# Two cross-partition maxima moved from GpSimd to TensorE and VectorE

## Chip, core and metric

The kernel runs on one NeuronCore of a Trainium2 chip. The metric is the device time of one execution in microseconds (us). A core has a matrix engine (TensorE, PE in the profile, with PEld for its weight loads), a vector engine (VectorE, DVE), an activation engine (ScalarE, ACT), a general engine (GpSimd, POOL) and SyncE (SP), which here issues most DMAs. Each engine works through its own queue in order; engines wait for each other by semaphores.

## The reference

The input `x` has the shape (16, 256, 64). A depthwise convolution of five taps and stride 2, a group norm and a leaky slope give `h` of (16, 128, 64). An attention layer over pooled hash buckets is added to it, and then a feed-forward layer with one shared and eight private experts, of which each token uses two:

```
h = tok(x, w, b, gamma, beta, alpha)
h = h + attn(layernorm(h), rotations, norm1, q_w, kv_w, norm2, fc1, fc2)
h = h + ffn(layernorm(h), Wr, W1s, b1s, W2s, b2s, W1p, b1p, W2p, b2p)

shared = gelu(x @ W1s + b1s) @ W2s + b2s
mask   = top-2 of softmax(x @ Wr), renormalised
priv_e = gelu(x @ W1p[e] + b1p[e]) @ W2p[e] + b2p[e]
out    = shared + sum_e priv_e * mask_e
```

The weights that the change is about are the query weight, the hash rotations, `fc1`, the router `Wr`, `W1s` and `W1p`.

## The kernel before

**Tiling.** The 16 sequences are worked through in four groups of four (512 tokens, `g` 0 to 3). A group goes through the stages of the table `STAGE` (convolution and norm, hashing, pooling, scores, softmax, values, `fc1`, `fc2`, the final norm), then through `route` and `spread` (the two best experts and their weights), and then through 18 chunks of hidden features: `up` (two matrix products a chunk and a GELU), `down` (the product back), `sum` and `fold`. The work of the later groups is laid between the chunks of the earlier ones.

**Scaled weights in two halves.** Products with the six weight segments run in float16. Each segment is multiplied by a power of two, `w_scale`, that comes from its largest absolute value, and split into a high part `w_hi` and a remainder `w_lo`; a product is the sum of both. The scale of a segment must be the same on all 128 partitions, so its maximum is taken first along each partition (DVE, `maxima`, line 746, result `w_amax`, 128 partitions by 6 columns) and then over the partitions. The second step is one instruction on POOL, `partition_all_reduce` (line 582): once for the four segments of the *head* (query, rotations, `fc1`, router) and once for the two of the *rest* (`W1s`, `W1p`). DVE turns the result `w_max` into `w_pow`, `w_inv` and `w_scale` (`scales`, line 752, a chain of four small instructions). ScalarE writes the high parts (`high_parts`, line 611). The low parts of the head are DVE's (`low_parts`, line 762), those of the rest POOL's, in four pieces (line 594).

**What waits for the scales.** The first transposes of normalised activations on the TensorE (stage 5 of group 0, line 1099) wait for the low parts of the head; the very first `up` waits for the last low part of the rest (line 1053). ScalarE's high parts and its copies of the weights' constants wait for `w_scale`.

**Order.** A planner, `schedule()` (line 183), runs once when the program is built. It holds a list of turns: those of `STAGE` for each group, those of `PREP` (line 85) for the weights, and the rest, each with an engine, an estimated length and the turns that it follows. At each step it takes, from the turns whose predecessors are placed, the one with the lowest score (earliest start, less an urgency from `URGENT`, less 3.381 times the length of the longest path behind it) and puts it next in its engine's queue. The queues so found are fixed in the program. In the idle times that the planner sees on the TensorE before the first `up`, it puts filler products (line 1211) into a bank that is otherwise not in use then, for 60% of the idle time. The planner counts 0.5 us for each partition reduction.

In `PREP`, `act 0` makes the weights ready in SBUF, `dve 0` and `dve 3` take the maxima along the partitions, `pool 0` and `pool 3` those over them, `dve 1` and `dve 4` the scales, `act 1` and `act 4` the high parts, `dve 2` the low parts of the head, `act 5` scales the rest in place, and `pool 5` to `8` are the low parts of the rest. `pe 0` makes small products of the biases.

**Names.** `vv` is a variance plus epsilon and `rr` its inverse root, made on POOL by a power (line 534). `xhat`, `yhat` and `xf` are the three normalised activations, `xs` their two float16 halves. `yc` is the centred convolution output and, after lines 877 and 880, the affine group norm. `rmax`, `req` and `oh` are steps of the one-hot hash buckets, `gve` the variance of a group norm.

Of the kernel before, what the change touches and what calls it, by code (L numbers as in the profile page):

```python
# [25 lines left out]
ALU = mybir.AluOpType  # L26
ACT = mybir.ActivationFunctionType
AX = mybir.AxisListType.X

P = 128  # L30
C = 64
# [52 lines left out]

PREP = [("act", 0, 2.1, [("stage", "act", 1)]), ("dve", 0, 0.7, ["act0"]), ("pool", 0, 0.5, ["dve0"]), ("pe", 0, 0.8, ["act0"]),
        ("dve", 1, 0.6, ["pool0"]), ("act", 1, 2.0, ["dve1", "pe0"]), ("dve", 2, 0.7, ["act1"]),
        ("dve", 3, 1.4, ["dve2"]), ("pool", 3, 0.5, ["dve3"]), ("dve", 4, 0.6, ["pool3"]), ("act", 4, 2.4, ["dve4"]),
        ("act", 5, 2.4, ["act4"])] + [("pool", 5 + k, 1.25, ["act5"] if k == 0 else [f"pool{4 + k}"]) for k in range(4)]


URGENT = {("conv", "pool", 0): 28, ("fold", "dve", 0): -6.4, ("fold", "pe", 0): -4.6, ("prep", "act", 4): -2.1,
          ("prep", "dve", 0): 14.8, ("prep", "dve", 3): -2.2, ("prep", "pe", 0): 1.2, ("prep", "pool", 0): 2.6,
          ("prep", "pool", 3): -1.1, ("prep", "pool", 5): -0.7, ("prep", "pool", 6): 2.2, ("prep", "pool", 7): 6.5,
          ("route", "act", 1): -4.2, ("route", "dve", 0): -3.1, ("route", "dve", 2): -0.3, ("route", "dve", 3): -8.3,
# [206 lines left out]
def build(nc, xp, stem_d, early_d, scan_d, late_d, out):  # L301
# [6 lines left out]
    with ctx:  # L308
# [20 lines left out]
        ones_mean = sb("ones_mean", [P, P])  # L329
        ones_row = sb("ones_row", [1, P])  # L330
        nhalf = sb("nhalf", [P, 8])
        x_taps = sb("x_taps", [P, GROUPS, GB, TAPS * C])
# [5 lines left out]
        w_amax = sb("w_amax", [P, 6])  # L338
        w_max = sb("w_max", [P, 6])
        w_some = sb("w_some", [P, 6])  # L340
# [77 lines left out]
        def bank(name, shape):  # L418
# [11 lines left out]
            augmented x_in0 x_in1 x_in2 x_in3 stem_in early_in scan_in late_in static pool_step prep_step  # L430
            gb1 misc_ps rot_wall wall brot_half consts16 amax_head amax_rest wmax_head wmax_rest scale_head scale_rest
            hi_head hi_rest scaled_rest lo_head lo_rest last_tap conv0 conv_rest
# [70 lines left out]
        def _(pool):  # L503
            chain = Chain(pool, s["pool_step"])


            for ap, value in [(ones_mean[:, :], 1.0 / (T * C)), (nhalf[:, :], -0.5), (ones_row[:, :], 1.0),
                              (vaug[:, :], 0.0), (kaug[:, :], 0.0)] + [(qT(k)[C:C + 1, :], 1.0) for k in range(2)] + [
                                  d for g in range(GROUPS) for d in ((xhat(g)[:, :, C:C + 1], 1.0), (pooled(g)[:, C + 1:C + 2], 1.0))]:
                chain.link(pool.memset(ap, value))  # L510
# [67 lines left out]

            def maxima(lo, hi, ready, done):

                pool.wait_ge(s[ready], 1)
                pool.partition_all_reduce(w_max[:, lo:hi], w_amax[:, lo:hi], P, bass.bass_isa.ReduceOp.max).then_inc(s[done], 1)

            def prep(_, k):
                if k == 0:
                    maxima(0, HEAD, "amax_head", "wmax_head")
                elif k == 3:
                    maxima(HEAD, 6, "amax_rest", "wmax_rest")
                elif k >= 5:

                    n = (1 + E) * FF // 4
                    at = (k - 5) * n
                    pool.wait_ge(s["scaled_rest"], 1)
                    pool.tensor_tensor(w_lo[:, W1S + at:W1S + at + n], late[:, LATE["w1s"] + at:LATE["w1s"] + at + n],
                                       w_hi[:, W1S + at:W1S + at + n], ALU.subtract).then_inc(s["lo_rest"], 1)
# [145 lines left out]
        def _(dve):  # L741
# [4 lines left out]
            def maxima(lo, hi, done):  # L746
# [3 lines left out]
                ins.then_inc(s[done], 1)  # L750

            def scales(lo, hi, ready, done):

                dve.wait_ge(s[ready], 1)
                pchain.link(dve.tensor_scalar(w_some[:, lo:hi], w_max[:, lo:hi], TINY, None, ALU.max))
                pchain.link(dve.tensor_scalar(w_pow[:, lo:hi].bitcast(U32), w_some[:, lo:hi].bitcast(U32), 0x7F800000, None,
                                            ALU.bitwise_and))
                pchain.link(dve.tensor_scalar(w_inv[:, lo:hi], w_pow[:, lo:hi], 1.0 / FULL, None, ALU.mult))
                dve.reciprocal(w_scale[:, lo:hi], w_inv[:, lo:hi]).then_inc(s[done], 1)
                dve.wait_ge(s[done], 1)  # L760
# [212 lines left out]
            def prep(_, k):  # L973
# [3 lines left out]
                elif k == 1:  # L977
                    scales(0, HEAD, "wmax_head", "scale_head")
                    dve.tensor_scalar(inv_q[:, :], w_inv[:, 0:1], 8.0 ** -0.5, None, ALU.mult)
                    dve.tensor_scalar(inv_r[:, :], w_inv[:, 3:4], 0.5, None, ALU.mult)  # L980
                elif k == 2:
                    low_parts(0, HEAD, "hi_head", "lo_head")
                elif k == 3:
                    dve.wait_ge(s["scan_in"], 16)
                    maxima(HEAD, 6, "amax_rest")
                elif k == 4:
                    scales(HEAD, 6, "wmax_rest", "scale_rest")
# [8 lines left out]
        def _(pe):  # L996
# [200 lines left out]
            def prep(_, k):  # L1197


# [69 lines left out]
```

## Time and profile before

| what | value |
|---|---|
| runs | 210.1, 211.7 and 213.46 us, median 211.7 |
| span of the profiled execution | 211.9 us (its time is not given apart from the span) |
| TensorE busy | 170.3 us, 80% |
| DVE busy | 131.6 us, 62% |
| ACT busy | 108.8 us, 51% |
| POOL busy | 89.6 us, 42% |
| mean granted TensorE clock | 0.887 of full speed |

The span is the time from the first to the last instruction. Busy shares are means over the whole span; the kernel has a first part of some 100 us in which the engines take turns and a second in which the TensorE is nearly always at work, so the rows below are read by stage. "Issue" as the releaser of an idle time means that the profile shows nothing that the engine waited for. The granted clock is given as a share of 2.4 GHz.

### The profile page before, as it was taken

Reading aid. Unit: us, or ns where it says so; the run is one execution under the profiler, and the core shown is the slowest. Engines: PE = TensorE matmul, PEld = TensorE weight load, DVE = VectorE, ACT = ScalarE, POOL = GpSimd, SP = SyncE. Lnnn points to the kernel's source line nnn. Section 1 sums busy time; section 2 is a strip of 40 time slices with the busy share of each in tenths; the row PEclk is TensorE's granted clock in tenths of the full one; section 3 lists DMA queues with packets and bytes.
Section 4 is the critical chain, followed back from the end, with each engine's and each line's share of the span. In section 5 each row is a group of like instructions: output and inputs, shape, how many; then the busy total and the mean of one; then the engine's idle time right before and its main releaser. Section 6 shows DMA issues by size and latency. Waiting matters only on the chain.

```text
span 211.9 us, 3007 instructions
## 1 busy us (share of the span) xinstructions
PE 170.3 (80%) x946; PEld 100.6 (47%) x946; DVE 131.6 (62%) x436; ACT 108.8 (51%) x178; POOL 89.6 (42%) x118
## 2 busy tenths in 40 slices
PE   1689400999881528899999999999999999999971
PEld 1579300789760516797357543357532352232210
DVE  0759107458954089669789779848589627643541
ACT  2050030310644009446986966887957765777450
POOL 5785006664320296934451354520175301820242
PEclk9999955556999757559999999999999999999996
DMA  6994000000000000000000000000000100001001
GB/s 180 422 391 147 0 0 2 0 3 0 2 3 2 0 0 0 0 0 5 0 0 3 0 0 3 7 19 0 3 0 0 26 0 3 0 2 25 3 0 25
DMA packets 4815, 6.75 MB, mean 32 GB/s; under 512 B 2240, under 2 KB 4288, under 8 KB 4672
## 3 DMA queue, kind: packets, MB, share of 16 engines
q1 hardware_dynamic: 4656, 6.23, 8.1%
q10 hardware_dynamic: 144, 0.33, 0.8%
q8 instruction: 8, 0.13, 0.2%
q14 instruction: 7, 0.06, 0.1%
HBM read 6.04 MB, written 0.52 MB: 31 GB/s over the span
## 4 chain that ended last, share of the span: by engine, by line
PE 64%; issue 13%; DVE 10%; POOL 7%; DMA 3%; ACT 1%; POOLq 1%; ACTq 0%; DVEq 0%
PE Y L1078 16%; PE H L1012 9%; PE H L1013 7%; PE H L1214 6%; PE Tb L1189 4%; PE S L1148 4%; DMA x_taps<-in_xp_dram 3%; PE Tb L1169 3%; PE S L1044 2%; PE Ub L1138 2%; PE S L1012 2%; PE Ub L1020 2%; POOL prod L523 2%; POOL rr L534 2%; PE S L1013 1%
## 5 line engine op out<-in xcount | busy, mean ns | idle before, releaser
L630 ACT ACTIVATE g_ring<-H,early,w_inv 128x512 f32<-128x512 f32 x72 | 54.1, 775 | 23.9 <-PE H L1013 15.1
L1078 PE MATMUL Y<-g_ring,late 128*64 128x512 f32 x144 | 38.3, 616 | 0.0
L1214 PE MATMUL H<-ones_mean 128*128 128x128 f32 x172 | 34.5, 368 | 4.3 <-POOLq L511 4.3
L534 POOL TENSOR_TENSOR rr<-vv,nhalf 128x4 f32<-128x4 f32 x16 | 16.6, 1040 | 45.2 <-DVE vv L966 28.5
L1214 PEld LDWEIGHTS H<-ones_mean 128*128 128x128 f32 x172 | 31.3, 273 | 5.6 <-POOLq L511 4.3
L547 POOL TENSOR_TENSOR zsum<-zsum,zt 128x512 f32<-128x512 f32 x16 | 20.4, 1272 | 19.3 <-DVE zt L845 19.0
L1012 PE MATMUL H<-xT,w_hi 128*128 128x512 f16 x72 | 27.6, 384 | 0.3 <-ACT g_ring L630 0.3
L1013 PE MATMUL H<-xT,w_lo 128*128 128x512 f16 x72 | 27.3, 379 | 0.0
L621 ACT ACTIVATE xT<-Ub 128x512 f16<-128x512 f16 x12 | 7.1, 593 | 21.6 <-PE Ub L1020 21.5
L1012 PEld LDWEIGHTS H<-xT,w_hi 128*128 128x128 f16 x72 | 7.4, 103 | 21.2 <-issue 17.0
L1020 PE MATMUL Ub<-ident,xs 128*128 128x128 f16 x48 | 5.0, 232 | 14.5 <-DVE w_lo L766 13.6
L845 DVE SCALAR_TENSOR_TENSOR zt<-Y,early,mbc 128x512 f32<-128x512 f32 x16 | 12.0, 751 | 6.4 <-PE Y L1078 5.6
L838 DVE COPY mbc<-S 128x512 f32<-128x512 f32 x16 | 11.0, 687 | 7.9 <-PE S L1044 7.9
L520 POOL TENSOR_TENSOR prod<-x_taps,stem 128x256 f32<-128x256 f32 x15 | 11.2, 745 | 7.8 <-issue 7.0
L1078 PEld LDWEIGHTS Y<-g_ring,late 128*64 128x64 f32 x144 | 7.3, 135 | 14.4 <-issue 11.6
L1020 PEld LDWEIGHTS Ub<-ident,xs 128*128 128x128 f16 x48 | 3.6, 105 | 16.9 <-issue 14.7
L1148 PE MATMUL S<-kbd,qT 65*128 65x256 f32 x32 | 10.0, 454 | 1.6 <-issue 1.6
L661 ACT ACTIVATE sexp<-sexp 128x512 f32<-128x512 f32 x8 | 4.9, 628 | 12.2 <-DVE sexp L935 12.2
L1189 PEld LDWEIGHTS Tb<-late,fg 128*128 128x128 f32 x64 | 9.4, 227 | 1.1 <-issue 0.8
L796 DVE TENSOR_SCALAR yhat<-r,mv,rr 128x64 f32<-128x64 f32 x16 | 6.3, 455 | 5.2 <-POOL rr L534 5.2
L1189 PE MATMUL Tb<-late,fg 128*128 128x64 f32 x64 | 9.3, 309 | 0.0
L1148 PEld LDWEIGHTS S<-kbd,qT 65*128 65x128 f32 x32 | 6.8, 224 | 4.7 <-issue 3.4
(169 smaller groups left out, 302.5 us busy)
## 6 DMA issues: line engine op xcount, KB each, us to landing
x_taps<-in_xp_dram SPq DMA_DIRECT2D x4, 640.0 KB, 10.3
late<-in_late_dram SPq DMA_DIRECT2D x1, 1792.0 KB, 12.4
early<-in_early_dram SPq DMA_DIRECT2D x1, 647.0 KB, 8.2
scan<-in_scan_dram SPq DMA_DIRECT2D x1, 576.0 KB, 9.0
out_dram<-ot SPq DMA_DIRECT2D x4, 128.0 KB, 1.9
stem<-in_stem_dram ACTq DMA_DIRECT2D x1, 320.0 KB, 4.3
```

The lines of the kernel that those rows point to most:

```text
L520: chain.link(pool.tensor_tensor(prod[:, :, tap], x_taps[:, g, :, tap], bc(CW[:, tap], 1, [P, GB, C]), ALU.mult))
L534: pool.tensor_tensor(out_ap, in_ap, exponent, ALU.pow).then_inc(s[done], 1)
L547: pool.tensor_tensor(zsum(g)[:, :], zsum(g)[:, :], zt[:, j % 2, :], ALU.add).then_inc(s["zadd"], 1)
L630: act.activation(g_ring[:, n % 4, :], H[:, n % 2, :], ACT.Gelu, bias=early[:, col:col + 1], scale=w_inv[:, 4:5] if shared else w_inv[:, 5: ...
L845: dve.scalar_tensor_tensor(zt[:, j % 2, :], Y[:, (j + 1) % 2, :], early[:, EARLY["b2p"] + j:EARLY["b2p"] + j + 1], mbc[:, j, :], ALU.add, ...
L1012: pe.matmul(out_ap, w_hi[:, at:at + n], rhs, start=True, stop=False)
L1013: return pe.matmul(out_ap, w_lo[:, at:at + n], rhs, start=False, stop=True)
L1020: ins = pe.transpose(U16[:, P * b:P * b + P], xs[:, b, :, :].rearrange("p k c -> p (k c)"), ident16[:, :])
L1078: ins = pe.matmul(Y[C * half:C * half + C, bank_, :], w, g_ring[:, (CHUNKS * g + n) % 4, :], start=opens, stop=(k == 0 or not opens), skip ...
L1148: ins = pe.matmul(S[:, b // 2, 256 * (b % 2):256 * (b % 2) + 256], qT(g)[:, P * b:P * b + P], kbd(g)[:, b, :, :].rearrange("p h m -> p (h ...
L1189: ins = pe.matmul(Tb[:, C * b:C * b + C], fg(g)[:, c, P * b:P * b + P], fc2w[:, c, :], start=(c == 0), stop=(c == 1))
L1214: pe.matmul(H[:, 0, 0:P], ones_mean[:, :], ones_mean[:, :], start=True, stop=True)
```

## The change

The reduction over the partitions is made by other engines. For the head and for the rest, in this order:

- the TensorE transposes the columns of `w_amax`, so that each of them becomes a row of 128 numbers on one partition, in the second bank of `H` (columns 0 to 127);
- DVE takes the maximum along each row (`w_top`) and writes a small diagonal matrix (`w_diag`): the unit matrix times that maximum;
- the TensorE multiplies a matrix of ones (`ones4`, 4 by 128) with the diagonal, so that every partition gets all maxima, in columns 128 and on of the same bank;
- `scales` reads them there instead of from `w_max`.

`PREP` gets the turns `pe 1`, `dve 6`, `pe 2` for the head and `pe 3`, `dve 7`, `pe 4` for the rest in place of `pool 0` and `pool 3`, each with an urgency of 2.6. Some other estimated lengths change: `dve 1` from 0.6 to 0.8, `dve 2` from 0.7 to 2.5, `dve 4` from 0.6 to 0.7. The planner runs again with them, so that the order of other turns may change too. One memset for `ones4` is added on POOL at the start.

```diff
-PREP = [("act", 0, 2.1, [("stage", "act", 1)]), ("dve", 0, 0.7, ["act0"]), ("pool", 0, 0.5, ["dve0"]), ("pe", 0, 0.8, ["act0"]),
-        ("dve", 1, 0.6, ["pool0"]), ("act", 1, 2.0, ["dve1", "pe0"]), ("dve", 2, 0.7, ["act1"]),
-        ("dve", 3, 1.4, ["dve2"]), ("pool", 3, 0.5, ["dve3"]), ("dve", 4, 0.6, ["pool3"]), ("act", 4, 2.4, ["dve4"]),
+PREP = [("act", 0, 2.1, [("stage", "act", 1)]), ("dve", 0, 0.7, ["act0"]), ("pe", 0, 0.8, ["act0"]),
+        ("pe", 1, 0.3, ["dve0"]), ("dve", 6, 0.4, ["pe1"]), ("pe", 2, 0.3, ["dve6"]),
+        ("dve", 1, 0.8, ["pe2"]), ("act", 1, 2.0, ["dve1", "pe0"]), ("dve", 2, 2.5, ["act1"]),
+        ("dve", 3, 1.4, ["dve2"]), ("pe", 3, 0.3, ["dve3"]), ("dve", 7, 0.4, ["pe3"]), ("pe", 4, 0.3, ["dve7"]),
+        ("dve", 4, 0.7, ["pe4"]), ("act", 4, 2.4, ["dve4"]),
...
-            def maxima(lo, hi, ready, done):
-
-                pool.wait_ge(s[ready], 1)
-                pool.partition_all_reduce(w_max[:, lo:hi], w_amax[:, lo:hi], P, bass.bass_isa.ReduceOp.max).then_inc(s[done], 1)
-
             def prep(_, k):
-                if k == 0:
-                    maxima(0, HEAD, "amax_head", "wmax_head")
-                elif k == 3:
-                    maxima(HEAD, 6, "amax_rest", "wmax_rest")
-                elif k >= 5:
+                if k >= 5:
...
+            def diagonal(part, n):
+
+                rest = int(part == "rest")
+                dve.wait_ge(s[f"amaxt_{part}"], 1)
+                dve.tensor_reduce(w_top[0:n, rest:rest + 1], H[0:n, 1, 0:P], AX, ALU.max).then_inc(s[f"top_{part}"], 1)
+                dve.wait_ge(s[f"top_{part}"], 1)
+                dve.tensor_scalar(w_diag[0:n, rest, 0:n], early[0:n, EARLY["ident"]:EARLY["ident"] + n], w_top[0:n, rest:rest + 1],
+                                  None, ALU.mult).then_inc(s[f"diag_{part}"], 1)
...
-                pchain.link(dve.tensor_scalar(w_some[:, lo:hi], w_max[:, lo:hi], TINY, None, ALU.max))
+                pchain.link(dve.tensor_scalar(w_some[:, lo:hi], H[:, 1, P:P + hi - lo], TINY, None, ALU.max))
...
             def prep(_, k):
-
+                part, lo, hi = ("head", 0, HEAD) if k < 3 else ("rest", HEAD, 6)
+                if k in (1, 3):
+                    if k == 3:
+                        pe.wait_ge(s["scale_head"], 1)
+                    pe.wait_ge(s[f"amax_{part}"], 1)
+                    pe.transpose(H[0:hi - lo, 1, 0:P], w_amax[:, lo:hi], ident).then_inc(s[f"amaxt_{part}"], 1)
+                    return
+                if k in (2, 4):
+                    pe.wait_ge(s[f"diag_{part}"], 1)
+                    n = hi - lo
+                    pe.matmul(H[:, 1, P:P + n], ones4[0:n, :], w_diag[0:n, k // 4, 0:n], start=True, stop=True).then_inc(
+                        s[f"wmax_{part}"], 1)
+                    return
```

## Rows read from the trace of the kernel before

**Rows 1.** The page, chain that ended last, share of the span by engine.
```profile
PE 64%; issue 13%; DVE 10%; POOL 7%; DMA 3%; ACT 1%; POOLq 1%; ACTq 0%; DVEq 0%
```

**Rows 2.** Stages: us; PE, PEld, DVE, ACT, POOL busy; PEclk, DMA share, GB/s.
```profile
32.16:59.60 27.44, 21.48 (x127) 18.80 (x127) 19.69 (x55) 6.65 (x13) 15.30 (x20) 0.65 0.01 2
59.60:72.70 13.10, 7.20 (x52) 5.99 (x52) 4.33 (x22) 3.59 (x4) 0.37 (x1) 0.87 0.00 1
72.70:101.60 28.90, 21.50 (x118) 17.77 (x119) 22.26 (x67) 14.85 (x21) 20.04 (x23) 0.70 0.00 1
101.60:211.90 110.30, 103.86 (x569) 42.88 (x568) 72.72 (x259) 77.18 (x117) 39.35 (x43) 0.98 0.02 6
```

**Rows 3.** Order of time, 18 to 37 us: start, duration, instruction, idle before.
```profile
21.09 0.16 DVE L889 TENSOR_SCALAR vv<-mv 128x4 f32<-128x4 f32 x1
24.87 0.39 POOL L582 PARTITION_ALL_REDUCE w_max<-w_amax  x1 [5.68 <-issue]
25.29 0.17 DVE L755 TENSOR_SCALAR w_some<-w_max 128x4 f32<-128x4 f32 x1 [4.03 <-POOL w_max L582]
...
26.98 0.29 ACT L616 ACTIVATE w_hi<-early,w_scale 128x8 f16<-128x8 f32 x1
...
32.16 1.05 POOL L534 TENSOR_TENSOR rr<-vv,nhalf 128x4 f32<-128x4 f32 x1 [6.90 <-issue]
...
34.47 1.78 DVE L766 SCALAR_TENSOR_TENSOR w_lo<-wall,w_scale,w_hi 128x64 f16<-128x64 f32 x3
...
36.96 0.59 PE L1020 MATMUL Ub<-ident,xs 128*128 128x128 f16 x4 [13.61 <-DVE w_lo L766]
```

**Rows 4.** Order of time, 57 to 75 us.
```profile
58.56 0.36 DVE L943 RECIPROCAL rden<-Tb 128x32 f32<-128x32 f32 x1 [0.45 <-PE Tb L1169]
...
60.93 0.17 DVE L952 TENSOR_SCALAR vv<-mv 128x4 f32<-128x4 f32 x1
61.01 0.41 DVE L866 TENSOR_TENSOR yc<-y_all,Ub 128x256 f32<-128x256 f32 x1
...
65.33 0.37 POOL L582 PARTITION_ALL_REDUCE w_max<-w_amax  x1 [5.83 <-issue]
65.73 0.17 DVE L755 TENSOR_SCALAR w_some<-w_max 128x2 f32<-128x2 f32 x1 [4.31 <-POOL w_max L582]
...
66.54 0.29 DVE L899 TENSOR_REDUCE rmax<-Tb 128x16 f32<-128x128 f32 x1
...
69.28 0.16 DVE L872 TENSOR_SCALAR gve<-Tb 128x4 f32<-128x4 f32 x1 [0.82 <-PE Tb L1097]
72.71 0.71 POOL L520 TENSOR_TENSOR prod<-x_taps,stem 128x256 f32<-128x256 f32 x1 [7.01 <-issue]
...
74.60 2.34 DVE L796 TENSOR_SCALAR yhat<-r,mv,rr 128x64 f32<-128x64 f32 x4 [5.17 <-POOL rr L534]
```

**Rows 5.** DMA queues, 19 to 32.5 us.
```profile
DMA packets 0, 0.00 MB, mean 0 GB/s; under 512 B 0, under 2 KB 0, under 8 KB 0
```

**Rows 6.** Order of time, 13 to 18 us.
```profile
13.55 0.43 PE L1097 MATMUL Tb<-sqs,ones_mean 128*128 128x4 f32 x2
...
13.84 1.63 PE L1214 MATMUL H<-ones_mean 128*128 128x128 f32 x6
...
14.64 0.15 DVE L749 TENSOR_REDUCE w_amax<-early 128x1 f32<-128x8 f32 x1
...
15.39 2.34 DVE L877 SCALAR_TENSOR_TENSOR yc<-yc,grstd,stem 128x64 f32<-128x64 f32 x4 [0.60 <-POOL grstd L534]
...
17.40 5.95 PE L1214 MATMUL H<-ones_mean 128*128 128x128 f32 x38
```

**Rows 7.** Order of time, 44 to 45 us, a transpose on the TensorE.
```profile
44.76 0.40 PE L1131 MATMUL Tb<-early,pooled 128*66 128x128 f32 x1
```

**Rows 8.** Order of time, 6 to 7 us, POOL.
```profile
6.71 1.77 POOL L601 TENSOR_TENSOR y_all<-x_taps,stem 128x256 f32<-128x256 f32 x1 [2.51 <-DMA x_taps<-in_xp_dram]
```

**Rows 9.** Busy time in 2 us stretches: one in the first gap, columns as above.
```profile
28.00:30.00 2.00, 0.00 (x0) 0.00 (x0) 0.00 (x0) 0.61 (x4) 0.00 (x0) 0.50 0.00 0
```

More of the change, by code:

```diff
@@ L83 @@
          ("route", 0, "T", "dve", 0), ("route", 3, "U", "dve", 3)] + [("spread", j, f"S{j % 2}", "dve", j) for j in range(PAIRS)]
-PREP = [("act", 0, 2.1, [("stage", "act", 1)]), ("dve", 0, 0.7, ["act0"]), ("pool", 0, 0.5, ["dve0"]), ("pe", 0, 0.8, ["act0"]),
-        ("dve", 1, 0.6, ["pool0"]), ("act", 1, 2.0, ["dve1", "pe0"]), ("dve", 2, 0.7, ["act1"]),
-        ("dve", 3, 1.4, ["dve2"]), ("pool", 3, 0.5, ["dve3"]), ("dve", 4, 0.6, ["pool3"]), ("act", 4, 2.4, ["dve4"]),
+PREP = [("act", 0, 2.1, [("stage", "act", 1)]), ("dve", 0, 0.7, ["act0"]), ("pe", 0, 0.8, ["act0"]),
[4 rows of a table added]
         ("act", 5, 2.4, ["act4"])] + [("pool", 5 + k, 1.25, ["act5"] if k == 0 else [f"pool{4 + k}"]) for k in range(4)]
 URGENT = {("conv", "pool", 0): 28, ("fold", "dve", 0): -6.4, ("fold", "pe", 0): -4.6, ("prep", "act", 4): -2.1,
-          ("prep", "dve", 0): 14.8, ("prep", "dve", 3): -2.2, ("prep", "pe", 0): 1.2, ("prep", "pool", 0): 2.6,
-          ("prep", "pool", 3): -1.1, ("prep", "pool", 5): -0.7, ("prep", "pool", 6): 2.2, ("prep", "pool", 7): 6.5,
+          ("prep", "dve", 0): 14.8, ("prep", "dve", 3): -2.2, ("prep", "pe", 0): 1.2, ("prep", "pe", 1): 2.6,
+          ("prep", "pe", 2): 2.6, ("prep", "pe", 3): 2.6, ("prep", "pe", 4): 2.6, ("prep", "dve", 6): 2.6, ("prep", "dve", 7): 2.6,
+          ("prep", "pool", 5): -0.7, ("prep", "pool", 6): 2.2, ("prep", "pool", 7): 6.5,
           ("route", "act", 1): -4.2, ("route", "dve", 0): -3.1, ("route", "dve", 2): -0.3, ("route", "dve", 3): -8.3,
@@ L330, in build @@
         ones_row = sb("ones_row", [1, P])
+        ones4 = sb("ones4", [4, P])
         nhalf = sb("nhalf", [P, 8])
@@ L338, in build @@
         w_amax = sb("w_amax", [P, 6])
-        w_max = sb("w_max", [P, 6])
+        w_top = sb("w_top", [4, 2])
+        w_diag = sb("w_diag", [4, 2, 4])
         w_some = sb("w_some", [P, 6])
@@ L430, in build @@
             augmented x_in0 x_in1 x_in2 x_in3 stem_in early_in scan_in late_in static pool_step prep_step
-            gb1 misc_ps rot_wall wall brot_half consts16 amax_head amax_rest wmax_head wmax_rest scale_head scale_rest
+            gb1 misc_ps rot_wall wall brot_half consts16 amax_head amax_rest amaxt_head amaxt_rest top_head top_rest diag_head diag_rest wmax_head wmax_rest scale_head scale_rest
             hi_head hi_rest scaled_rest lo_head lo_rest last_tap conv0 conv_rest
@@ L504, in _ @@
             chain = Chain(pool, s["pool_step"])
-            for ap, value in [(ones_mean[:, :], 1.0 / (T * C)), (nhalf[:, :], -0.5), (ones_row[:, :], 1.0),
+            for ap, value in [(ones_mean[:, :], 1.0 / (T * C)), (nhalf[:, :], -0.5), (ones_row[:, :], 1.0), (ones4[:, :], 1.0),
                               (vaug[:, :], 0.0), (kaug[:, :], 0.0)] + [(qT(k)[C:C + 1, :], 1.0) for k in range(2)] + [
@@ L980, in prep @@
                     dve.tensor_scalar(inv_r[:, :], w_inv[:, 3:4], 0.5, None, ALU.mult)
+                elif k == 6:
+                    diagonal("head", HEAD)
+                elif k == 7:
+                    diagonal("rest", 6 - HEAD)
                 elif k == 2:
```

## The prediction

> **What bounds the kernel now.** I read the chain of waits first, then the table of busy time by stage, then the instructions in order of time around the two reductions.
>
> The chain of waits gives 64% of the span to the TensorE and 13% to "issue", time in which an engine waited for nothing that the profile shows [rows 1]. The table by stage tells where each lies [rows 2]: from 101.6 us to the end the TensorE is busy for 103.86 of 110.30 us, at a granted clock of 0.98. That stretch is bound by the TensorE, and the change puts nothing into it. Before it, engines wait for each other, and what shortens the critical path there moves the last 110 us forward as a whole.
>
> The order of time shows where "issue" lies. GpSimd (POOL) has done its convolution piece by 19.19 us. The partition reduction starts at 24.87 with 5.68 us of idle time ahead of it that nothing released, though its input, the row maxima, had been there since 14.79 [rows 3, 6]. It takes 0.39 us. The next POOL instruction, the inverse root `rr` of group 0, starts at 32.16 after 6.90 us of the same idle, while its input `vv` was written by 21.25 [rows 3]. The second reduction repeats this: 5.83 us ahead of it, 0.37 us of work, 7.01 us behind it [rows 4]. Together 25.4 us, all four beside the only instruction of its kind. No DMA packet moves in the first of these stretches [rows 5], so neither data nor code fetched by a DMA queue explains the wait. The Trainium skill has a rule for the first half of it (GPSIMD Engine Reference, Instruction dispatch): the first call of a freshly loaded routine pays about 6 us without an instruction in the profile. The 5.68 and 5.83 us agree; by that rule alone, 12 of the 25.4 us would leave with the reductions, and the 6.90 and 7.01 us behind them are this trace's own.
>
> **The change part by part.**
>
> First reduction, removed. POOL has `rr` free when `vv` is there, 21.25 us, instead of 32.16: up to 10.9 us.
>
> What comes in its place: a transpose on the TensorE, a row maximum and a small diagonal on VectorE (DVE), a product on the TensorE, then the scales as before. The nearest rows: the 128x66 transpose took 0.40 us [rows 7]; a reduction over 128 PSUM elements a partition took 0.29 (`rmax` [rows 4]); a small DVE scalar operation 0.17 (`w_some` [rows 3]); a product with four columns 0.43 [rows 6]. With about 0.05 us from engine to engine, some 1.5 us instead of 0.39.
>
> Where it lies: the planner gives the two new DVE steps an urgency of 2.6 and a long rank, since all of the first group's products hang on them, so I expect the diagonal ahead of the group-0 affine step `yc` in DVE's queue. DVE then waits for the TensorE. The row maxima are there at 14.79 us; the TensorE is through with three fillers at 15.47 us (six rows of 1.63 us, two to a filler) and may have up to three more put ahead, 0.8 us [rows 6]. The transpose, maximum and diagonal end 1.0 us after that, at 16.5 to 17.3, and `yc`, which began at 15.39, is held by 1.1 to 1.9 us; if the planner puts the diagonal behind it, by nothing. I take 1.2. Queued behind that wait on DVE are the whole affine step and its statistics; `vv` comes at 22.45 instead of 21.25, POOL's `rr` (1.05 us) is done at 23.55. From there the old path holds: 3.75 us from the end of `rr` (33.21), over `xhat` and DVE's low parts, to the TensorE's transposes (36.96) [rows 3]. So these start at 27.3 instead of 36.96: **9.7 us**, with ends 9.0 and 10.9. The scales (0.8 us by the second set, 65.73 to 66.54 [rows 4]) fit on DVE beside `rr`, and ScalarE's high parts end 1.98 us after the scales begin (27.27 less 25.29), at 24.4, before DVE turns to the low parts at 24.8 (1.26 us after `rr`, as 34.47 is after 33.21 [rows 3]). Without that cover they would cost up to 1.0 us.
>
> Second reduction, removed. `vv` of the second norm is written by 61.10 us, its use `yhat` starts at 74.60 [rows 4]. In between DVE's queue holds `yc` of a later group (0.41), the scales (0.8 us) and the one-hot work up to `gve` (66.54 to 69.44, 2.9 us, with a wait for the TensorE of 0.82 in it). Back to back that reaches `yhat` at 61.10 + 0.41 + 0.8 + 2.9 + 0.1 = 65.3, by when `rr` is long done (one `prod` of 0.71 us and 1.05 of its own). That gives 9.3 us; late next is DVE's queue, no longer POOL. The second diagonal is charged against it: DVE waits for a transpose that stands behind the TensorE's value products, about where it has 0.45 us of idle before `rden` anyway [rows 4]. The price lies between 0 and 0.40 + 0.29 + 0.17 + 0.1 = 1.0 us; I take 1.0, as the planner ranks it ahead of `rden`. **8.3 us**.
>
> The clock. In the 13.6 us that the TensorE stood still before 36.96, its granted clock fell to 0.50, which is 1.2 of 2.4 GHz [rows 3, 9], and the stretches 32.16 to 59.60 and 72.70 to 101.60 ran at 0.65 and 0.70 [rows 2]. After the change its fillers, which ended at 23.35 [rows 6] and are pushed back some 2 us by the two new products, end about 2 us before the transposes; so I expect the first stretch mostly at 2.4 GHz. Bounds of what this returns: nothing below, and above it the busy time lost, 21.48 x 0.35 + 21.50 x 0.30 = 7.5 + 6.5 = 14 us. Not all of it is on the path; I take **3 us**, some half of the first stretch's loss, and nothing of the second's.
>
> Costed at nothing: one more small memset at the start, as POOL then waits 2.51 us for the first input [rows 8]; the TensorE's order around its fillers. No DMA is issued by what moves, and SP's queue is not touched; POOL's queue only loses two turns.
>
> The sum: 9.7 + 8.3 + 3 = 21.0 us. Made against the span of 211.9 that leaves 190.9; the median of the runs, 211.7, stands 0.2 below that span, so what lies around it is under a run's scatter. **191 us.**
>
> **The rivals.**
>
> *The clock comes back in both stretches.* For it: nearly all of the TensorE's standstill hangs on the two gaps. Against: the second stretch has short waits of its own, and its clock may fall at them as before. With 8 to 10 us instead of 3, about 185 us. Chance 0.15.
>
> *The second gap was cover.* Its 13.1 us also held 3.59 us of ScalarE's work and 7.20 us of the TensorE's [rows 2]; if POOL's convolution pieces or the weights' low parts are late next, the second gap gives little. 9.7 + 1 leaves 201 us. Against it: DVE itself stood idle for 5.17 us at the gap's end until POOL's `rr` came [rows 4]. Chance 0.12.
>
> *The gaps don't belong to the reduction* but to POOL at these two places, and stay. Then only prices remain: 1.2 + 1.0 us of waits on DVE less 0.8 us of reductions. That is 212 to 214 us, no change. Against it: four gaps beside two instructions, and no packet of code in the first [rows 5]. Chance 0.03. The same time would follow from the Trainium skill's table of engines (GPSIMD Engine Reference, Engine selection), which sends a reduction along the partitions to GPSIMD: instruction against instruction, 0.38 us against 1.5, the trace agrees, but the gaps around it decide.
>
> *Slower: the long stretch loses its clock.* The new order could let the TensorE enter its 110 us stretch with waits that halve its clock, as after the first gap [rows 9]. Each us at 1.2 GHz does half a us of work; the 18 us of the two gaps are eaten after 36 us at the low clock, and from some 44 us on it would be slower by over 2%, 216 us and more. Against it: 0.98 over 110 us, with 94% of it busy [rows 2]. Chance 0.03.
>
> **How the numbers follow.** My forecast has 0.67, with its own range from 187 (no waits on DVE, the clock a little better) to 196 (no clock gain, both waits at their upper ends). The range over the cases, 183 to 201, takes in the clock rival and the cover rival and leaves out the last two. A difference of 2%, some 4 us, is about what this measurement can tell from no change (three runs span 210.1 to 213.46). Faster: forecast, clock and cover, 0.94. Within 2%: 0.03. Slower: 0.03.
>
> **What would show it.** In the changed kernel's profile: no POOL idle over 2 us released by "issue" before `rr` of group 0 and of the second norm; the first transposes of `xs` near 27 us, `yhat` of group 0 some 20 us earlier than 74.6; a wait of DVE for the TensorE of about 1 us before each row maximum; a granted clock near 1.0 from 27 to 50 us. The long stretch must keep its 110 us. If a 6 us gap remains on POOL, or the first transposes come after 31 us, the prediction is wrong in its first step; if they come on time and the total doesn't, in the second or in the clock.

## The result and the profile after

The changed kernel takes 191.18 us (median of four runs, 190.20 to 191.92), beside 212.58 for the kernel before; the ratio is 0.903, with a 95% interval of 0.893 to 0.913. The forecast was 191, with a range of 183 to 201. Some executions of one and the same kernel take 1.5% longer and more at a lower granted clock; the ratios in this document leave these out, the medians don't. The profiled execution took 190.52 us at a span of 188.7, so 1.8 us lie around the span.

The page of the changed kernel, chain that ended last, share of the span by engine:

```profile
PE 71%; DVE 15%; ACT 4%; DMA 3%; issue 3%; POOL 1%; POOLq 1%; ACTq 0%; DVEq 0%
```

"Issue" has 3% of the chain where it had 13% [rows 1].

To see where the 23.2 us between the two profiled spans (211.9 and 188.7) went, both kernels are cut at the same four events: the first transposes of `xs` of group 0, its scores, its `yhat`, and the first product of the experts. Each row is one stretch: its length, busy time of PE, PEld, DVE, ACT and POOL with the number of instructions, the granted clock, DMA share and GB/s. The kernel before:

```profile
0.00:36.96 36.96, 16.30 (x84) 15.21 (x85) 16.26 (x45) 6.57 (x24) 17.74 (x37) 0.87 0.45 164
36.96:51.38 14.42, 14.42 (x76) 12.51 (x76) 9.05 (x31) 2.38 (x4) 9.29 (x12) 0.51 0.00 1
51.38:74.60 23.22, 14.26 (x104) 12.25 (x102) 11.29 (x37) 7.86 (x13) 4.97 (x8) 0.93 0.01 1
74.60:99.36 24.76, 19.26 (x101) 16.75 (x102) 20.30 (x55) 12.62 (x19) 17.39 (x20) 0.66 0.00 1
99.36:211.90 112.54, 106.10 (x586) 43.90 (x585) 74.69 (x271) 79.41 (x119) 40.19 (x43) 0.98 0.02 6
```

The changed kernel:

```profile
0.00:25.99 25.99, 16.90 (x100) 16.07 (x101) 15.63 (x47) 6.58 (x24) 17.45 (x37) 0.87 0.63 233
25.99:39.41 13.42, 13.06 (x75) 11.20 (x76) 9.61 (x31) 2.38 (x4) 9.25 (x12) 0.62 0.00 0
39.41:55.12 15.71, 12.69 (x101) 10.72 (x102) 12.08 (x39) 7.75 (x13) 6.49 (x8) 1.00 0.01 2
55.12:76.25 21.13, 17.30 (x114) 15.75 (x114) 18.40 (x56) 12.62 (x19) 15.42 (x18) 0.84 0.00 1
76.25:188.70 112.45, 105.98 (x586) 43.91 (x585) 74.69 (x271) 79.41 (x119) 40.15 (x43) 0.99 0.02 6
```

| stretch | before | after | less by | forecast |
|---|---|---|---|---|
| to the first transposes | 36.96 | 25.99 | 10.97 | 9.7 |
| to the scores | 14.42 | 13.42 | 1.00 | 3 (the clock) |
| to `yhat` | 23.22 | 15.71 | 7.51 | 8.3 |
| to the experts' first product | 24.76 | 21.13 | 3.63 | 0 |
| to the end | 112.54 | 112.45 | 0.09 | 0 |

The long last stretch is the same to 0.1 us, with the same number of TensorE instructions (586): what was won ahead of it moved it forward whole.

**The first reduction's place.** Order of time in the changed kernel (start, duration, instruction, idle time before it with its releaser), in answer to [rows 3, 6]:

```profile
14.49 0.15 DVE L877 TENSOR_SCALAR gve<-Tb 128x4 f32<-128x4 f32 x1
15.10 1.03 POOL L539 TENSOR_TENSOR grstd<-gve,nhalf 128x4 f32<-128x4 f32 x1
...
15.38 0.27 PE L1212 MATMUL H<-early,w_amax 128*4 128x128 f32 x1
...
15.69 0.28 DVE L752 TENSOR_REDUCE w_top<-H 4x1 f32<-4x128 f32 x1 [1.04 <-PE H L1212]
16.00 0.22 DVE L754 TENSOR_SCALAR w_diag<-early,w_top 4x4 f32<-4x4 f32 x1
...
16.16 1.79 DVE L882 SCALAR_TENSOR_TENSOR yc<-yc,grstd,stem 128x64 f32<-128x64 f32 x4
...
16.27 0.38 PE L1217 MATMUL H<-w_diag,ones 4*128 4x4 f32 x2 [0.40 <-DVE w_diag L754]
...
18.86 0.43 DVE L886 SCALAR_TENSOR_TENSOR ysq<-yc,stem 128x256 f32<-128x256 f32 x1
...
20.92 0.16 DVE L894 TENSOR_SCALAR vv<-mv 128x4 f32<-128x4 f32 x1
...
21.22 1.02 POOL L539 TENSOR_TENSOR rr<-vv,nhalf 128x4 f32<-128x4 f32 x1 [2.67 <-DVE vv L894]
...
25.99 0.38 PE L1029 MATMUL Ub<-ident,xs 128*128 128x128 f16 x4 [1.37 <-DVE w_lo L771]
```

POOL's `rr` starts 0.14 us after `vv`, with no "issue" ahead of it. The new chain, from the transpose at 15.38 to the end of the product at 16.65, takes 1.27 us: 0.27 for the transpose, 0.28 for the row maximum, 0.22 for the diagonal, 0.38 for the product, and the hops. DVE idles 1.04 us for the transpose. But `yc` could not have begun much earlier: the planner also put `gve` behind the row maxima (14.49 instead of 14.02), and `grstd`, which `yc` needs, ended at 16.13. The diagonal ended at 16.22. Between `yc` and `vv`, the step `ysq` is shorter than in the kernel before (0.43 us instead of 0.84):

```profile
18.63 0.84 DVE L881 SCALAR_TENSOR_TENSOR ysq<-yc,stem 128x256 f32<-128x256 f32 x1
```

**The second reduction's place**, in answer to [rows 4]:

```profile
44.58 1.98 PE L1178 MATMUL Tb<-vbd,eT 128*128 128x72 f32 x16
...
47.71 0.27 PE L1212 MATMUL H<-early,w_amax 128*2 128x128 f32 x1
...
48.02 0.28 DVE L752 TENSOR_REDUCE w_top<-H 2x1 f32<-2x128 f32 x1 [1.86 <-PE H L1212]
...
48.47 0.34 DVE L948 RECIPROCAL rden<-Tb 128x32 f32<-128x32 f32 x1
...
50.82 0.17 DVE L957 TENSOR_SCALAR vv<-mv 128x4 f32<-128x4 f32 x1
...
51.13 1.01 POOL L539 TENSOR_TENSOR rr<-vv,nhalf 128x4 f32<-128x4 f32 x1 [1.99 <-DVE vv L957]
...
55.04 0.16 DVE L877 TENSOR_SCALAR gve<-Tb 128x4 f32<-128x4 f32 x1 [0.54 <-PE Tb L1106]
55.12 0.97 DVE L801 TENSOR_SCALAR yhat<-r,mv,rr 128x64 f32<-128x64 f32 x4
```

No POOL instruction is released by "issue" here either; `yhat` follows `gve` at once. But the second transpose has not started before 47.71, though the value products ended at 46.56, and DVE, with nothing ahead of `rden` but this diagonal, waits: `rden` starts 1.91 us after the value products, where it started 0.03 us after them before (56.55 + 1.98 = 58.53 and 58.56).

**The clock.** Stretches of 2 us of the changed kernel, columns as above:

```profile
24.00:26.00 2.00, 0.63 (x7) 0.46 (x6) 2.00 (x4) 0.30 (x3) 1.84 (x4) 1.00 0.01 4
...
30.00:32.00 2.00, 2.00 (x16) 1.60 (x16) 0.80 (x5) 0.00 (x0) 0.00 (x0) 0.50 0.00 0
...
62.00:64.00 2.00, 0.00 (x0) 0.00 (x0) 1.93 (x10) 1.98 (x2) 1.06 (x2) 1.00 0.00 0
...
66.00:68.00 2.00, 2.00 (x12) 2.00 (x11) 1.93 (x3) 0.63 (x2) 2.00 (x3) 0.50 0.00 0
```

The granted clock was 1.00 at 24 to 26 us, but fell to 0.50 at about 28.4 us and stayed there up to 38.7, with the TensorE busy in the whole stretch from 30 to 32 us by the records. It was 0.50 again from 66 us, behind two microseconds without a single product.

### The profile page after: what moved, and what is told of

It is laid out like the page before. It is cut to its first block, busy times and chain, and to the rows that moved or that the text cites. A ratio compares the mean times of both kernels' runs of the same rounds, so it can differ in the third digit from the quotient of the medians.

```text
span 188.7 us, 3050 instructions
## 1 busy us (share of the span) xinstructions
PE 165.9 (88%) x970; PEld 97.6 (52%) x970; DVE 130.4 (69%) x440; ACT 108.7 (58%) x178; POOL 88.8 (47%) x117
## 4 chain that ended last, share of the span: by engine, by line
PE 71%; DVE 15%; ACT 4%; DMA 3%; issue 3%; POOL 1%; POOLq 1%; ACTq 0%; DVEq 0%
PE Y L1087 18%; PE H L1021 10%; PE H L1022 8%; PE H L1235 6%; PE Tb L1198 5%; PE Tb L1178 4%; PE S L1157 4%; DMA x_taps<-in_xp_dram 3%; PE S L1053 3%; PE S L1166 2%; PE Ub L1029 2%; PE Ub L1147 2%; DVE yhat L801 1%; ACT xT L617 1%; PE S L1021 1%
## 5 line engine op out<-in xcount | busy, mean ns | idle before, releaser
L1235 PE MATMUL H<-ones_mean 128*128 128x128 f32 x190 | 34.0, 339 | 4.6 <-POOLq L516 4.6
L1157 PE MATMUL S<-kbd,qT 65*128 65x256 f32 x32 | 8.2, 388 | 2.9 <-issue 2.8
L643 ACT ACTIVATE ysq<-yc 128x256 f32<-128x256 f32 x4 | 1.7, 415 | 14.5 <-DVE yc L871 14.5
L1178 PEld LDWEIGHTS Tb<-vbd,eT 128*128 128x128 f32 x64 | 8.6, 210 | 0.8 <-issue 0.5
L1178 PE MATMUL Tb<-vbd,eT 128*128 128x72 f32 x64 | 8.9, 291 | 0.0
L1157 PEld LDWEIGHTS S<-kbd,qT 65*128 65x128 f32 x32 | 5.7, 189 | 5.8 <-issue 4.9
```

The lines of the kernel that those rows point to most:

```text
L1157: ins = pe.matmul(S[:, b // 2, 256 * (b % 2):256 * (b % 2) + 256], qT(g)[:, P * b:P * b + P], kbd(g)[:, b, :, :].rearrange("p h m -> p (h ...
L1178: ins = pe.matmul(Tb[:, P * b:P * b + C + HEADS], eT(g)[:, 2 * b + half, :], vbd(g)[:, b, half, :], start=(half == 0), stop=(half == 1))
L1235: pe.matmul(H[:, 0, 0:P], ones_mean[:, :], ones_mean[:, :], start=True, stop=True)
```

## The experiments

**1 and 2. One reduction put back, its result unused.** In each, the changed kernel gets one partition reduction back into POOL's queue, at the place of the head's or of the rest's; nothing waits for its result.

```diff
+                if k == 0:      # second kernel: k == 3, amax_rest, columns HEAD:6
+                    pool.wait_ge(s["amax_head"], 1)
+                    chain.link(pool.partition_all_reduce(w_idle[:, 0:HEAD], w_amax[:, 0:HEAD], P, bass.bass_isa.ReduceOp.max))
...
+ORDER["pool"].insert(ORDER["pool"].index(("conv", 1, 8)) + 1, ("prep", 0, 0))   # second: behind ("conv", 3, 2), ("prep", 0, 3)
```

> The changed kernel, with one partition reduction put back into GpSimd's queue at the head's old place (behind the last convolution piece of group 1, ahead of the inverse root of group 0); its result goes to a buffer that nothing reads. Theory, the stall belongs to the reduction and costs what of it lies on the path: two idle times of 5.5 to 7 us around 0.4 us of work come back, the inverse root starts near 32 us instead of 21.2, and of the 11 us about all is lost: 202 us, 200 to 204. Rival, the stalls belonged to the place in GpSimd's program or to the old order: no gap, 191 us. Second rival, DVE's wait for the result was what cost, not GpSimd's own standstill: the gap comes back but the time stays under 196 us.

> The changed kernel, with one partition reduction put back at the rest's old place in GpSimd's queue (between the third and the fourth convolution piece of group 3); its result goes to a buffer that nothing reads. Theory: a stall of 12 to 13 us comes back there, the second norm's inverse root is late by about 10 us, and the time is 200 us, 197 to 203. Rival, the second stall was cover for other work (the cover rival of the prediction): 192 to 195 us. Rival, no stall: 191 us.

Measured: 202.94 us with the head's (ratio to the kernel before 0.969, interval 0.957 to 0.981) and 202.61 with the rest's (0.964, 0.952 to 0.977). Order of time with the head's:

```profile
24.26 0.39 POOL L589 PARTITION_ALL_REDUCE w_idle<-w_amax  x1 [5.56 <-issue]
...
31.45 1.05 POOL L541 TENSOR_TENSOR rr<-vv,nhalf 128x4 f32<-128x4 f32 x1 [6.80 <-issue]
```

and with the rest's:

```profile
51.94 0.17 DVE L962 TENSOR_SCALAR vv<-mv 128x4 f32<-128x4 f32 x1
...
54.27 0.37 POOL L589 PARTITION_ALL_REDUCE w_idle<-w_amax  x1 [5.62 <-issue]
...
61.56 1.51 POOL L527 TENSOR_TENSOR prod<-x_taps,stem 128x256 f32<-128x256 f32 x2 [6.91 <-issue]
...
64.25 1.93 DVE L806 TENSOR_SCALAR yhat<-r,mv,rr 128x64 f32<-128x64 f32 x4 [8.48 <-POOL rr L541]
```

Each brings back its pair of idle times (5.56 and 6.80, 5.62 and 6.91 us) and some 11.5 us of time: 11.8 and 11.4 over 191.18. Nothing reads the results, so it is not the wait for the maxima that costs, but POOL standing still ahead of `rr`. In the second, `vv` is ready at 52.11 and `yhat` starts at 64.25. The two prices add up to 23.2 us, of the size of the whole gain (21.4 us of median), so that little is left for the new order of the other turns. The rivals that the gaps stay, and that the second one was cover, are out.

**3. Two reductions in a row.**

```diff
                 pool.wait_ge(s[ready], 1)
+                chain.link(pool.partition_all_reduce(w_idle[:, lo:hi], w_amax[:, lo:hi], P, bass.bass_isa.ReduceOp.max))
                 pool.partition_all_reduce(w_max[:, lo:hi], w_amax[:, lo:hi], P, bass.bass_isa.ReduceOp.max).then_inc(s[done], 1)
```

> The kernel before, with each of its two partition reductions issued twice in a row, the first of each pair into a buffer that nothing reads. Theory, the idle time is paid for the change of GpSimd's routine, once on the way there and once on the way back: the second of a pair starts within 0.5 us of the first, and the time is that of before plus about 1 us, 213 to 215 us. Rival, each call pays it: 5.7 us or more between the two of a pair and 223 us or more.

Measured: 213.48 us in one run, beside a median of 212.48 for the kernel before; a single time can't tell 1 us, so the trace decides. Order of time:

```profile
24.13 0.39 POOL L583 PARTITION_ALL_REDUCE w_idle<-w_amax  x1 [5.55 <-issue]
24.62 0.37 POOL L584 PARTITION_ALL_REDUCE w_max<-w_amax  x1
...
32.03 1.05 POOL L535 TENSOR_TENSOR rr<-vv,nhalf 128x4 f32<-128x4 f32 x1 [7.04 <-issue]
```

The second of the pair starts 0.10 us after the first ends, and the way back costs 7.04 us as before (the second pair: 0.10 us apart, 6.80 us behind it). So the idle time is paid once for the change of what POOL runs, in each direction, and not for each call. The Trainium skill's rule (GPSIMD Engine Reference, Instruction dispatch) puts about 6 us on the first call of a freshly loaded routine; the traces agree with 5.55 to 5.84 us on the way there, and show 6.77 to 7.04 on the way back as well.

**4. The planner's lengths alone.** The kernel before with the change's lengths for DVE, and nothing else.

```diff
-        ("dve", 1, 0.6, ["pool0"]), ("act", 1, 2.0, ["dve1", "pe0"]), ("dve", 2, 0.7, ["act1"]),
+        ("dve", 1, 0.8, ["pool0"]), ("act", 1, 2.0, ["dve1", "pe0"]), ("dve", 2, 2.5, ["act1"]),
...
-("dve", 4, 0.6, ["pool3"])
+("dve", 4, 0.7, ["pool3"])
```

> The kernel before with only the planner's lengths of the change (scales 0.8 and 0.7, low parts 2.5), the reductions still on GpSimd. It tells what a different order gives by itself. Theory, the order gave nothing: within 2 us of before, 210.5 to 214.5 us. Rival, a good part of the gain is the planner's better order: 207 us or less.

Measured: 211.7 us, ratio 1.0045 (0.9986 to 1.0105). The lengths, and the order that follows from them, gave nothing with the old instructions.

**5 and 6. The second diagonal's wait.** Beside kernels 5 to 7 the changed kernel ran again for comparison.

> The changed kernel as it is, for a comparison beside the next three on the same chip: 190 to 192 us.

It took 191.98 us (ratio 0.914, 0.909 to 0.919). First the rest's transpose alone was moved ahead in the TensorE's queue (`move` takes a turn out of a queue and puts it behind another):

```diff
+move("pe", ("prep", 0, 3), ("stage", 0, 22))
```

> The changed kernel with the rest's transpose moved ahead in the TensorE's queue, from behind the transposes of group 1 and a group-norm mean of group 2 to right behind the value products of group 0. In the changed kernel DVE waits 1.86 us for it ahead of `rden`. Theory, that wait is the price of the second diagonal and lies on the path: the wait falls to about 0.8 us, the time by 0.8 to 1.2 us. Rival, DVE's wait is hidden behind other work: `rden` starts earlier and `yhat` does not, the time stays.

Measured: 191.23 us, ratio 0.911 (0.907 to 0.915). Order of time:

```profile
45.50 2.06 PE L1187 MATMUL Tb<-vbd,eT 128*128 128x72 f32 x16
...
47.71 0.28 DVE L761 TENSOR_REDUCE w_top<-H 2x1 f32<-2x128 f32 x1 [1.51 <-PE H L1221]
...
48.31 0.34 DVE L957 RECIPROCAL rden<-Tb 128x32 f32<-128x32 f32 x1
```

`rden` starts 0.75 us after the value products (45.50 + 2.06 = 47.56) instead of 1.91, as expected, and `yhat` follows it after 6.64 us as in the changed kernel (6.65). But the 1.2 us can't be told in the time, since the intervals overlap. Nor do they show in the stretch from the scores to `yhat`, 16.40 us against 15.71, as the granted clock was 0.79 in it here and 1.00 there; kernel 11 below gives a stretch at the same clock. Then the rest's whole chain was moved into waits of the hashing stage:

```diff
+for engine, turn, after in [("dve", ("prep", 0, 3), ("stage", 1, 0)), ("dve", ("prep", 0, 7), ("stage", 1, 2)),
+                            ("dve", ("prep", 0, 4), ("stage", 0, 7)), ("pe", ("prep", 0, 3), ("stage", 0, 6)),
+                            ("pe", ("prep", 0, 4), ("stage", 1, 2))]:
+    move(engine, turn, after)
```

> The changed kernel with the whole chain of the rest (its maxima, transpose, diagonal, product and scales) moved some 20 us ahead, into waits of DVE in the hashing stage of group 0; the same instructions. Theory, the second diagonal with its wait (1.86 and 0.5 us) and the scales (0.8 us) lie on the path between the scores and `yhat`, and in the earlier place they lie in waits: 2.5 to 3.5 us less than the changed kernel, 188 us. Rival, the work is only carried into an equally tight stretch: what is won before `yhat` is lost before the scores, 191 us.

Measured: 191.26 us, ratio 0.910 (0.905 to 0.915): not the 188 that was expected. Order of time:

```profile
38.90 3.50 PE L1169 MATMUL S<-kbd,qT 65*128 65x256 f32 x8 [2.47 <-issue]
...
46.02 1.96 PE L1190 MATMUL Tb<-vbd,eT 128*128 128x72 f32 x16
...
48.02 0.36 DVE L960 RECIPROCAL rden<-Tb 128x32 f32<-128x32 f32 x1 [2.62 <-PE Tb L1190]
```

The wait is gone, 0.04 us from the value products (47.98) to `rden`. But the clock was lower in this profile: the scores took 3.50 us instead of the 1.97 of the changed kernel's profile, and the value products ended 9.1 us after the scores' start (38.90 to 47.98) instead of 7.15 (39.41 to 46.56). The move did not bring this, as kernel 11 below shows the same low clock without it. The scales' 0.8 us were no gain: `rden` to `yhat` takes 6.67 us without them and 6.65 with them, as DVE now waits for the products of the hash.

**7. More fillers ahead of the first transposes.**

```diff
+ORDER["pe"][ORDER["pe"].index(("stage", 0, 5)) - 1] = ("filler", 0, 26)
```

> The changed kernel with four more fillers (26 instead of 22) ahead of the first transposes, which cover the 1.37 us that the TensorE stands idle there. The granted clock falls at about 28.7 us in the changed kernel, and stays at 0.50 up to 38.5. Theory, that fall follows from the idle time: the clock holds, and the 13.4 us from the first transposes to the scores become about 11, the time 189 us. Rival, it follows from the thin work behind the transposes: the clock falls as before, the time stays at 191 us.

Measured: 193.42 us, ratio 0.922 (0.918 to 0.927), 1.4 us above the changed kernel beside it, by intervals that just touch. Its stretches from the first transposes to the scores and on to `yhat`:

```profile
26.55:39.34 12.79, 11.11 (x76) 9.45 (x76) 9.61 (x31) 2.38 (x4) 9.23 (x12) 0.79 0.00 0
39.34:57.65 18.31, 16.27 (x101) 14.17 (x102) 12.17 (x39) 7.85 (x13) 6.48 (x8) 0.77 0.01 2
```

The idle time was not covered: 1.82 us stood ahead of the first transposes in this profile, more than the 1.37 us of the changed kernel's, because the fillers before it ran at 1.00 here (20 to 22 us) and at 0.60 there. The clock held longer all the same, to about 34 us (0.79 over the first of these stretches instead of 0.62), which brought 0.63 us (12.79 instead of 13.42), and then stayed at 0.50 through the scores and the softmax: 18.31 us instead of 15.71. So neither theory held. That the four fillers put the fall into a stretch where it costs more is not shown, since kernel 11 shows nearly the same two stretches without them. The same 12.79 us stood in kernels 5 and 6, where the clock was 1.00 in this stretch; that is what the first stretch is worth at the full clock, 1.63 us under the 14.42 of before.

**8 to 11. Fillers where the clock falls next.** In kernel 6 the clock fell behind idle times ahead of group 0's scores (2.47 us) and ahead of group 1's (2.65 us). The first of these idle times is 2.47 us in kernels 5 and 11 as well. Four kernels fill one or both: the eighth has kernel 6 with the first line, the ninth with both, the tenth with the second, and the eleventh is the changed kernel with the second line alone.

```diff
+ORDER["pe"][ORDER["pe"].index(("stage", 0, 10)) - 1] = ("filler", 0, 17)
+ORDER["pe"][ORDER["pe"].index(("stage", 1, 10)) - 1] = ("filler", 0, 13)
```

> The kernel with the rest's chain moved ahead, and nine more fillers (17 instead of 8) in the 2.47 us that the TensorE stands idle ahead of group 0's scores; the clock fell to 0.50 there and the scores took 3.50 us instead of 1.97. Theory, what the earlier place of the rest's chain won is eaten by the clock that falls at this idle time: with it covered the scores take 2 us, the value products end some 1.9 us earlier, and the time is 189 to 190 us. Rival, the clock falls a few us later all the same, in the softmax between scores and values: no gain, 191 us or more.

> As the kernel just before, and nine more fillers (13 instead of 4) in the 2.65 us of idle time ahead of group 1's scores, where the clock fell a second time (scores 3.75 us). Theory: the second fall goes as well, from `yhat` to the first product of the experts in 21 us or less instead of 22.95, 187 to 189 us. Rival: the clock falls later in the same stretch, and the time is that of the kernel just before.

> The kernel with the rest's chain moved ahead, and the nine more fillers only ahead of group 1's scores, not ahead of group 0's. With both, the clock held at 1.00 from about 42 us on, but group 0's fillers ran at 0.50 and the scores came 3.9 us later than without them. Theory, the two sets are separate: this one keeps 3 us from `yhat` to the experts' first product and the other's delay goes: 185 to 188 us. Rival, the second holds only because the first had brought the clock up: 190 to 191 us.

> The changed kernel with nothing but the nine more fillers (13 instead of 4) ahead of group 1's scores. Theory: the clock's fall at that place goes, the stretch from `yhat` to the experts' first product falls from 21 to 23 us to below 20, and the time to 187 to 189 us; what the earlier place of the rest's chain is worth is the difference to the kernel just before, 0 to 2 us. Rival, no change, 191 us.

| kernel | rest's chain early | fillers, group 0's scores | fillers, group 1's scores | us | ratio, interval |
|---|---|---|---|---|---|
| changed kernel | no | 8 | 4 | 191.98 | 0.914, 0.909 to 0.919 |
| 6 | yes | 8 | 4 | 191.26 | 0.910, 0.905 to 0.915 |
| 8 | yes | 17 | 4 | 190.62 | 0.895, 0.885 to 0.904 |
| 9 | yes | 17 | 13 | 187.15 | 0.879, 0.871 to 0.887 |
| 10 | yes | 8 | 13 | 189.10 | 0.893, 0.886 to 0.899 |
| 11 | no | 8 | 13 | 190.35 | 0.895, 0.886 to 0.903 |

The runs of before that the last four stand beside had medians of 213.1 and 213.3 us, those of the first two 211.9. From the scores to `yhat` and from there to the experts' first product, kernel 10:

```profile
41.40:55.34 13.94, 12.02 (x100) 10.26 (x99) 9.68 (x31) 7.27 (x13) 6.60 (x8) 1.00 0.01 2
55.34:74.98 19.64, 16.40 (x132) 14.52 (x131) 18.30 (x56) 12.98 (x20) 15.42 (x18) 1.00 0.00 1
```

and kernel 11, here from the first transposes on, with the start of its scores:

```profile
26.18:38.97 12.79, 8.65 (x76) 7.10 (x76) 9.61 (x31) 2.38 (x4) 9.23 (x12) 1.00 0.00 0
38.97:56.55 17.58, 15.54 (x101) 13.51 (x102) 12.18 (x40) 7.87 (x13) 6.49 (x8) 0.80 0.01 2
56.55:76.19 19.64, 17.82 (x131) 16.06 (x131) 18.30 (x56) 12.52 (x19) 15.42 (x18) 0.92 0.01 1
...
38.97 3.34 PE L1158 MATMUL S<-kbd,qT 65*128 65x256 f32 x8 [2.47 <-issue]
```

Kernel 5, from the scores to `yhat`:

```profile
38.55:54.95 16.40, 15.54 (x101) 13.59 (x102) 12.21 (x39) 7.30 (x13) 6.49 (x8) 0.79 0.01 2
```

From `yhat` to the experts' first product kernels 10 and 11 both take 19.64 us, where the changed kernel took 21.13, kernels 5 and 6, which have the same queues there, 22.95, and the kernel before 24.76. That is the second set of fillers. From the scores to `yhat` kernel 10 takes 13.94 us and the changed kernel 15.71, each at a clock of 1.00: the 1.77 us are the second diagonal's wait. Kernel 11 has that wait and the low clock (0.80), 17.58 us.

Up to group 0's scores kernels 5 and 11 have the changed kernel's queue on the TensorE, so what differs there differs between executions alone. In the profiles of kernels 5, 6 and 11 the fillers ahead of the first transposes ran at 0.50 to 0.52 from 20 to 22 us and ended late: 0.28 to 0.37 us of idle time was left, and the first stretch ran at 1.00. Sixteen fillers at its end then took 2.00 us and left 2.47 us idle ahead of the scores, and the clock fell in the scores. In the changed kernel's profile and in kernel 10's, 1.37 and 2.70 us of idle time stood ahead of the transposes and the clock fell in the first stretch. The sixteen fillers took 3.27 and 3.32 us and left no idle time, and from the scores to `yhat` the clock was 1.00. The idle time alone does not decide it: in experiment 1's profile 2.48 us of it stood ahead of the scores, and they and what follows ran at 1.00 (15.72 us).

So the low clock lay in the first stretch or in the second (in kernel 7 it reached from one into the other), and kernels are to be compared where it lay in the same one. Kernel 6's 15.79 us (0.78) against the 17.58 of kernel 11 gives 1.79 us for the early chain, as the 1.77 at 1.00 does. Kernel 5's 16.40 against 17.58 gives 1.18 us for the early transpose. DVE's wait was thus on the path, and at the full clock nothing was lost ahead of the scores for it (12.79 us in kernels 5, 6 and 11).

The eighth came out at 190.62 us, between its theory's 190 and its rival's 191. The tenth came out at 189.10 us, above the 185 to 188 of its theory and under its rival's 190; its first stretch ran at 0.53 in the profile and took 14.52 us, 1.73 more than the 12.79 at 1.00. The eleventh at 190.35 lies between theory and rival, since what it won behind `yhat` it lost ahead of it. Kernel 10's six runs lie between 188.96 and 189.25 us. Kernel 9 is the fastest, 187.15 us (seven runs from 186.33 to 190.57) and inside its theory's 187 to 189, and its interval touches neither 1 nor those of the changed kernel (0.893 to 0.913 and 0.909 to 0.919). Whether its first set of fillers is worth its place the runs don't settle: kernels 8 and 9 ran on another chip than 6 and than 10 and 11, and alone (kernel 8) the set took 190.62 us beside the 191.26 of kernel 6.

## Why the prediction was right, and where it was not

**The stalls belong to the reduction, and lie on the path:** shown, by experiments 1 and 2, each with its own pair of gaps and its own 11.5 us. The four gaps are gone from the changed kernel. The planner's new lengths gave nothing by themselves (experiment 4), and the two prices leave little for the rest of its new order.

**First reduction, 9.7 us forecast, 10.97 measured.** The transposes came at 25.99, forecast near 27, and `yhat` 19.5 us earlier, forecast 20. The old path from `rr` to the transposes held to the hundredth, 3.75 us (22.24 to 25.99). What failed is the price of DVE's wait, 1.2 us: `vv` came at 21.08, 0.17 earlier than before. The wait is there (1.04 us), but nearly all of it lay beside `grstd`, which the planner had made late in the same move, so that `yc` began 0.77 us later (16.16 instead of 15.39). The steps behind it then ran shorter, `yc` 1.79 us instead of 2.34 and `ysq` 0.43 instead of 0.84, and more than made this up. Why they ran shorter was not tested; before, POOL's pieces ran beside them up to 19.18, now up to 18.55. The forecast charged a wait by what stands behind it, and asked neither whether that work was ready nor whether it would keep its length. Of this 10.97, too, a part is the execution: in kernels 5 to 7, 10 and 11 the transposes came at 25.76 to 26.88 us.

**Second reduction, 8.3 us forecast, 7.51 measured.** `vv` to `yhat` was forecast as 4.2 us (61.10 to 65.3) and took 4.13 (50.99 to 55.12): DVE's queue was indeed late next. The price of the diagonal, 1.0 us, was mis-sized: 1.88, as the transpose stood not only behind the value products but behind the next group's transposes and a group-norm mean that waits for ScalarE. Experiments 5 and 6 took 1.16 and 1.87 us of it away, and at equal clocks 1.18 and 1.79 us less passed from the scores to `yhat`.

**The clock, 3 us forecast in the first stretch and none in the second.** This term was mis-sized and missed in its place. A granted clock near 1.0 was forecast from 27 to 50 us; the profile shows 0.50 from 28.4 to 38.7, although the TensorE's idle time ahead of the transposes had shrunk from 13.6 to 1.37 us, and the first stretch gave 1.00 us. With the same TensorE queue it took 14.22 us at 0.52 in experiment 2 and 12.79 at 1.00 in experiments 5 and 11, so 0.2 to 1.63 us is what the clock gave here: the upper bound of 7.5 us was far too wide, and the 3 us themselves lie above what the full clock is worth.

Between `yhat` and the experts, where nothing was forecast, the profile shows 3.63 us at a clock of 0.84 instead of 0.66. Without the second reduction this stretch took 21.13 to 22.95 us at 0.84 to 0.78 (the changed kernel, experiments 1 and 5 to 7), with it 24.76 before and 23.65 at 0.64 in experiment 2. So part of the 3.63 us belongs to the second stall, between 0.7 and 3.6 by these rows, and executions of the same queues differ by up to 1.8. How much of it is the clock and how much POOL's backlog behind the stall (`yhat` itself took 2.34 us beside POOL's pieces and 0.97 after) was not separated.

**The sum.** 21.0 us were forecast. The two profiled spans differ by 23.2 us, but by their spans the profiled execution before was about 1.1 us above its median (211.9 and 1.8 around it, beside 212.58), and the one after 0.7 below its own; the medians differ by 21.4. The forecast also took the span for the time: a span of 190.9 us means about 192.7. That the time came out at 191.18 is therefore luck in part: a first reduction worth more than its price allowed, a second worth less, a clock term that came back elsewhere, and 1.8 us around the span that were left out nearly cancel.

**The rivals.** The clock rival (185 us) came about at most in part: the clock was 0.62 instead of 0.51 in the first stretch and 0.84 instead of 0.66 behind `yhat`. Kernel 9, with fillers in two places, comes nearest to its time. The cover rival, the rival of the gaps that stay and that of the long stretch (0.99 of full clock after, 112.45 us) are out.

## What to carry to other kernels

An instruction ahead of which and behind which its engine stands idle is priced by that idle time, not by its row: here 0.39 and 0.37 us of work brought 12.6 and 12.8 us of it, and 11.8 and 11.4 us of time. Such a stall is worth removing where the engine's next instruction is on the path, and a longer chain over other engines (1.3 us here) is cheap if its waits lie beside waits that are there anyway; look up where in each queue its steps stand. When the stall is gone, look at the TensorE's clock stretch by stretch, in more than one execution: here it fell in one stretch or in its neighbour with the same queues, and a microsecond won showed only between stretches of the same clock. Fillers at the idle time ahead of group 1's scores kept the clock and brought 1.5 to 3.3 us in the stretch behind `yhat`.

## What was not expected of the hardware

- The way back from the partition reduction cost more than the way there: 6.77 to 7.04 us against 5.55 to 5.84, in all traces that have one, and for whichever instruction came next (`rr` or `prod`). Two reductions in a row were 0.10 us apart.
- The granted clock fell to 0.50 with the TensorE busy 2.00 of 2.00 us by the records, behind 1.37 us of idle time and then transposes and small products; in the kernel before it fell within the 13.6 us of standstill. Where it falls differs between executions of the same queues: the stretch from the first transposes to the scores ran at 0.62 in the changed kernel (13.42 us) and at 1.00 in kernel 5 (12.79), which issues the same up to there; in kernel 5 it fell in the scores, behind 2.47 us of idle time.
- 1.73 to 1.84 us of each run whose span was taken beside its time lie outside the span from the first to the last instruction.
